# Rows of pairs 3 to 7 and z of tiles 2 to 15 turned by way of a DRAM scratch and VectorE

## The chip, the cores and the metric

The kernel runs on one core of a Trainium2 chip. The metric is the device time of one execution in microseconds. The kernel before takes 263.64 us (median of 3 runs, 263.55 to 263.86). Its engines in the profile's names: PE is TensorE's matmul and PEld its weight load, DVE is VectorE, ACT is ScalarE, POOL is GpSimd, SP is SyncE, which here issues DMAs; SPq is its DMA queue.

## The reference

A gated cross-attention layer and a mixture-of-experts layer with low-rank experts, each behind a layer norm (without weights). x is 2048 x 256, the context 1601 x 256, all float32:

```python
def xattn(x, content):            # one head of 256
    queries, keys, values = x @ Wq.T + bq, content @ Wk.T + bk, content @ Wv.T + bv
    attn = softmax(queries @ keys.T / sqrt(256))
    return (x + attn @ values) @ Wo.T + bo

def ffn(x):                       # 8 experts, rank 64, the best 2
    top_gates, top_idx = top_k(x @ Wg.T + bg, 2)
    h = gelu(einsum('nd,erd->enr', x, W1))            # exact gelu
    eout = 2.0 * einsum('enr,edr->ned', h, W2)
    return sum(softmax(top_gates)[:, :, None] * take(eout, top_idx), axis=1)

x = x + tanh(g_xattn) * xattn(layernorm(x), ctx_1024)
x = x + tanh(g_ffn) * ffn(layernorm(x))
```

## The kernel before, in words

The instruction list of each engine is written out by hand, and nothing reorders it: an engine takes its list from top to bottom and waits at semaphores (`wait_ge`). Helpers such as `scores`, `up` or `normalize_z` append to one engine's list. A product of two float32 operands is three matmuls: each operand is split into a rounded part (`_hi`, made by ScalarE) and the rest (`_lo`, a subtraction on VectorE or GpSimd), and `three` (lines 470 to 472) multiplies hi by hi, hi by lo and lo by hi. So a group of TensorE's matmuls needs both parts of its operands.

**Tiling.** x has 16 tiles of 128 rows, taken in 8 pairs ("groups" g, 256 queries). The context has 13 tiles of keys, taken in 7 pieces of up to two tiles. xn is a pair's normalized rows, z a tile's normalized rows after the attention, ahead of the experts. Both are made with rows on partitions, and the products need features on partitions. In the kernel before TensorE turns them: `transpose_xn` (line 572, four transposes a pair) and `transpose_z` (line 720, two a tile) write PSUM bank T, from which ScalarE takes the rounded part (`xnT_high`, `zT_high`) and VectorE the rest (`xnT_low`, `zT_low`).

**The rounds of pairs.** For g = 2 to 7 TensorE does the scores of pair g and, between their pieces, weighs the values of pair g-2 by its probabilities, then projects pair g (`project`, into bank T). VectorE takes maxima of sets of scores and subtracts them (`set_max`, `less_max`), ScalarE copies scores, takes exponentials and rounds the probabilities (`pT_high`), and GpSimd makes their lo parts (`pT_low`, line 416). SP stacks some rows of the probabilities by two small DMAs a round.

**The tail.** For each tile t: `up(t)` (12 matmuls into banks S, for the hidden units and the router's logits), `route` and `spread_gates` on VectorE (best two, their difference, after ScalarE's tanh the `expert_gate`), `gelu` on ScalarE, `gate_hidden` on GpSimd (line 449: 512 gated hidden units), `transpose_hidden` (line 751, four transposes), `hT_high`, `hT_low`, `down(t)` (12 matmuls) and `finish` (the new row into X). TensorE's list in the steps u = 5 to 13 reads

```python
                up(u)
                transpose_z(u + 1)
                transpose_hidden(u - 1)
                down(u - 2)
```

and VectorE's step (`step2`) reads route(u), zT_low(u + 1), spread_gates(u), hT_low(u - 1), finish(u - 2). The buffers `hid` (gated hidden units) and `zb` (z) lie in `ctx_nat`, and `zT_hi`, `zT_lo`, `hT_hi` and `hT_lo` in `ctxT_hi` and `ctxT_lo`: the trace calls them by those names. In both kernels `S`, `A`, `B`, `T` are PSUM banks, and `sT`, `pT` the scores and probabilities. The moments of z come in batches on GpSimd (`z_moments`, lines 426 to 433); the second batch stands ahead of the first gating. ScalarE loads the table of gelu (line 1077) ahead of the last two roundings of probabilities.

## Time and profile before

| | us |
|---|---|
| median of 3 runs | 263.64 |
| profiled execution, its own time | 263.77 |
| its span (first to last instruction) | 262.0 |
| TensorE's matmuls busy | 256.3 (98%) |
| VectorE, ScalarE, GpSimd busy | 194.3, 152.0, 101.9 |

The profile shows one execution. The granted clock of TensorE was full throughout (1.000). The chain of waits is followed back from the last instruction; 89% of it is work of TensorE, with 2% each for DMA, GpSimd, ScalarE and VectorE. A row's duration for a group of matmuls in the chain is the time that the group holds TensorE; the mean of one in the view by line is longer, since matmuls overlap. All times below are us from the start of the span.

### The profile page before, as it was taken

To read this page: it belongs to the slowest core of one execution; us is meant where nothing else is said; L and a number is where in the kernel's file an instruction comes from. 1 tells how busy PE (TensorE), PEld (TensorE's weight loads), DVE (VectorE), ACT (ScalarE), POOL (GpSimd) and SP (SyncE) were. 2 spreads that over 40 slices of the span, in tenths; PEclk is the share of its full clock that TensorE was granted. 3 is DMA by queue.
4 is the path that set the end of the run, shared out by engine and by line. 5 is a ranking of instruction groups with operands and counts; after the bars stand their busy time and mean duration, and the time that the engine had idled before them with its cause. 6 is when DMAs were issued, how large, how long until landed. Compare 5 with 4: busy or idle time off the path is not lost.

```text
span 262.0 us, 5658 instructions
## 1 busy us (share of the span) xinstructions
PE 256.3 (98%) x2092; PEld 252.5 (96%) x2092; DVE 194.3 (74%) x472; ACT 152.0 (58%) x330; POOL 101.9 (39%) x138
## 2 busy tenths in 40 slices
PE   7899999999999999999999999999999999999995
PEld 6899999999999999999999999999999999999995
DVE  0886597897977985977788578767584496777784
ACT  3464635897566665574665555546594373566541
POOL 1021010473572373365166136237578153322221
PEclk9999999999999999999999999999999999999999
DMA  6770600100000000000000000000000001111112
GB/s 185 258 312 19 144 1 0 34 0 3 10 1 3 10 3 0 13 1 4 10 3 0 7 6 0 3 10 3 1 10 4 0 3 40 43 41 40 44 40 84
DMA packets 8131, 9.11 MB, mean 35 GB/s; under 512 B 3797, under 2 KB 6440, under 8 KB 7848
## 3 DMA queue, kind: packets, MB, share of 16 engines
q1 hardware_dynamic: 7560, 8.75, 10.1%
q8 instruction: 17, 0.28, 0.4%
q10 hardware_dynamic: 544, 0.00, 0.1%
q14 instruction: 10, 0.08, 0.1%
HBM read 5.98 MB, written 2.10 MB: 31 GB/s over the span
## 4 chain that ended last, share of the span: by engine, by line
PE 89%; DMA 2%; POOL 2%; ACT 2%; DVE 2%; SPq 1%; issue 1%; ACTq 0%; POOLq 0%
PE S L470 14%; PE S L471 14%; PE S L472 14%; PE A L470 11%; PE A L472 11%; PE A L471 11%; DMA ctx_nat<-in_ctx 2%; PE B L751 1%; PE T L472 1%; PE T L470 1%; PE T L471 1%; PE T L720 1%; PE A L751 1%; PE T L572 1%; POOL pT_lo L416 1%; DVE max_parts L1231 1%
## 5 line engine op out<-in xcount | busy, mean ns | idle before, releaser
L470 PE MATMUL S<-xnT_hi,KQ_hi 128*128 128x256 f32 (+1 forms) x208 | 59.0, 284 | 0.0
L472 PE MATMUL S<-xnT_hi,KQ_lo 128*128 128x256 f32 (+1 forms) x208 | 58.3, 280 | 0.0
L471 PE MATMUL S<-xnT_lo,KQ_hi 128*128 128x256 f32 (+1 forms) x208 | 58.3, 280 | 0.0
L470 PE MATMUL A<-VO_hi,pT_hi 128*128 128x258 f32 x192 | 55.4, 289 | 0.0
L472 PE MATMUL A<-VO_hi,pT_lo 128*128 128x258 f32 x192 | 54.4, 284 | 0.0
L471 PE MATMUL A<-VO_lo,pT_hi 128*128 128x258 f32 x192 | 54.3, 283 | 0.0
L416 POOL TENSOR_TENSOR pT_lo<-ctx_nat,pT_hi 128x512 fp32r<-128x512 f32 (+1 forms) x28 | 33.9, 1215 | 48.2 <-ACT pT_hi L970 48.1
L416 POOL TENSOR_TENSOR pT_lo<-sT_odd,pT_hi 128x512 fp32r<-128x512 f32 (+1 forms) x28 | 33.9, 1216 | 37.3 <-ACT pT_hi L970 37.2
L470 PEld LDWEIGHTS S<-xnT_hi,KQ_hi 128*128 128x128 f32 (+1 forms) x208 | 38.3, 184 | 0.6 <-issue 0.5
L471 PEld LDWEIGHTS S<-xnT_lo,KQ_hi 128*128 128x128 f32 (+1 forms) x208 | 38.3, 184 | 0.0
L472 PEld LDWEIGHTS S<-xnT_hi,KQ_lo 128*128 128x128 f32 (+1 forms) x208 | 38.3, 184 | 0.0
L471 PEld LDWEIGHTS A<-VO_lo,pT_hi 128*128 128x128 f32 x192 | 36.4, 190 | 0.0
L470 PEld LDWEIGHTS A<-VO_hi,pT_hi 128*128 128x128 f32 x192 | 36.4, 189 | 0.0
L472 PEld LDWEIGHTS A<-VO_hi,pT_lo 128*128 128x128 f32 x192 | 36.2, 189 | 0.0
L1231 DVE TENSOR_REDUCE max_parts<-sT_odd 128x256 f32<-128x1024 f32 (+1 forms) x12 | 26.3, 2203 | 11.3 <-ACT sT_odd L956 11.3
L1231 DVE TENSOR_REDUCE max_parts<-ctx_nat 128x256 f32<-128x1024 f32 (+1 forms) x12 | 26.2, 2190 | 7.8 <-ACT ctx_nat L956 7.8
L449 POOL TENSOR_TENSOR ctx_nat<-ctx_nat,expert_gate 128x512 f32<-128x512 f32 x14 | 14.6, 1044 | 32.1 <-DVE expert_gate L1415 32.1
L956 ACT ACTIVATE ctx_nat<-S 128x512 f32<-128x512 f32 (+1 forms) x28 | 15.5, 564 | 19.8 <-PE S L472 19.6
L956 ACT ACTIVATE sT_odd<-S 128x512 f32<-128x512 f32 (+1 forms) x28 | 15.9, 567 | 18.5 <-PE S L472 18.2
L970 ACT ACTIVATE pT_hi<-sT_odd 128x512 fp32r<-128x512 f32 (+1 forms) x28 | 16.5, 592 | 6.7 <-PE A L472 6.7
L970 ACT ACTIVATE pT_hi<-ctx_nat 128x512 fp32r<-128x512 f32 (+1 forms) x28 | 16.6, 597 | 5.3 <-PE A L472 5.2
L470 PE MATMUL S<-w1T_hi,ctxT_hi 128*128 128x260 f32 x64 | 18.5, 289 | 0.0
(200 smaller groups left out, 643.1 us busy)
## 6 DMA issues: line engine op xcount, KB each, us to landing
X<-in_x SPq DMA_DIRECT2D x2, 1024.0 KB, 10.7
out<-X SPq DMA_DIRECT2D x7, 256.0 KB, 2.0
ctx_nat<-in_ctx SPq DMA_DIRECT2D x2, 512.0 KB, 5.5
ctx_nat<-in_ctx SPq DMA_DIRECT2D x2, 256.0 KB, 3.8
w_kv<-in_L_ffn_W SPq DMA_DIRECT2D x1, 512.0 KB, 3.9
w_out<-in_L_ffn_W SPq DMA_DIRECT2D x2, 256.0 KB, 4.9
pT_lo<-pT_hi SPq DMA_DIRECT2D x8, 63.0 KB
wq<-in_L_xattn_Wq SPq DMA_DIRECT2D x1, 256.0 KB, 4.5
```

Source lines behind the costliest of these rows:

```text
L416: pool.tensor_tensor(piece_part(pT_lo, i), piece_part(sT[g % 2], i), f32(piece_part(pT_hi, i)), ALU.subtract).then_inc(s_pT_lo, 1)
L449: pool.tensor_tensor(hid[:, par], hid[:, par], expert_gate[:, par, :].unsqueeze(2).to_broadcast([P, E, R]), ALU.mult).then_inc(s_gated, 1)
L470: pe.matmul(dst, lhs_hi, rhs_hi, start=first, stop=False)
L471: pe.matmul(dst, lhs_hi, rhs_lo, start=False, stop=False)
L472: return pe.matmul(dst, lhs_lo, rhs_hi, start=False, stop=last)
L572: mm = pe.transpose(xn_bank(g)[:, at:at + P], xn[:, h, dc * P:(dc + 1) * P], ident[:])
L720: mm = pe.transpose(z_bank(t)[:, dc * P:(dc + 1) * P], zb[:, par, dc * P:(dc + 1) * P], ident[:])
L751: mm = pe.transpose(hidden_bank(t)[:, et * P:(et + 1) * P], flat[:, et * P:(et + 1) * P], ident[:])
L956: act.activation(piece_part(sT[g % 2], i), S[slot(g, i) % 4][0:k, 0:len(PIECES[i]) * Q], ACT.Copy).then_inc(s_copy, 1)
L970: act.activation(piece_part(pT_hi, i), piece_part(sT[g % 2], i), ACT.Copy).then_inc(s_pT_hi, 1)
L1231: dve.reduce_max(max_parts[:, s, :], sT[g % 2][:, n0:n1, :].rearrange("p n q -> p q n"), AX_X).then_inc(s_set, 1)
```

## The change

For pairs 3 to 7 `transpose_xn`, `xnT_high` and `xnT_low` go. SP writes the normalized rows to a DRAM scratch (two DMAs a pair, in runs of 128 bytes) and reads them back as blocks (one DMA, in runs of 1 KB) into `wq`, free by then. VectorE turns the blocks (`dve.transpose`, 32 x 32 elements each) into `wq_c`; ScalarE makes the rounded part from it in two copies (`turned_high`) and GpSimd the rest in two subtractions (`turned_low`). z of tiles 2 to 15 goes the same way, one DMA each way for a tile (`write_z`, in runs of 256 bytes, and `read_z`), with the turn in `turn_z`, the copy in `zT_high` and the subtraction in `zT_low`, now on GpSimd. Since features then come in another order (every second one to a chunk), w1, wg and z of tiles 0 and 1 are transposed in the same order, through strided views (`chunk_of_features`). z has four buffers in place of two, and ScalarE normalizes four tiles ahead in place of two. The stores of the output, which followed each other at the end of SP's list, now stand between the transfers of z. The load of the gelu table comes behind the last roundings of probabilities, and `gate_hidden(0)` ahead of the second batch of z moments.

```diff
+        FIRST_TURNED = 3
+        x_blocks = wq[:].rearrange("p h (b a j) -> p h b a j", b=4, a=DC)
+        x_turned = wq_c[:].rearrange("p h (b a i) -> p h b a i", b=4, a=DC)
+        x_scratch = nc.dram_tensor("x_scratch", [GROUPS, 2, 4, P, DC, 32], F32)
...
-        zb = ctx_flat[:, 2 * ER:2 * ER + 2 * D].rearrange("p (b d) -> p b d", b=2)
+        ZB = 4
+        z_end = 2 * ER + ZB * D
+        zb = ctx_flat[:, 2 * ER:z_end].rearrange("p (b d) -> p b d", b=ZB)
+        z_blocks = ctx_flat[:, z_end:z_end + 2 * D].rearrange("p (t b j a) -> p t b a j", t=2, b=4, a=DC)
+        z_turned = ctx_flat[:, z_end + 2 * D:z_end + 4 * D].rearrange("p (t b a i) -> p t b a i", t=2, b=4, a=DC)
+        z_scratch = nc.dram_tensor("z_scratch", [TILES, 4, P, DC * 32], F32)
...
+            def write_x(g):
+
+                sp.wait_ge(s_xn, 2 * g + 2)
+                for h in range(2):
+                    sp.dma_start(x_scratch[g, h].rearrange("q p a j -> p a q j"),
+                                 xn[:, h, :].rearrange("p (a q j) -> p a q j", a=DC, q=4)).then_inc(s_xw, 16)
+
+            def read_x(g):
+
+                if g == FIRST_TURNED:
+                    sp.wait_ge(s_small_mm, 1)
+                else:
+                    sp.wait_ge(s_xturn, turned(g) - 1)
+                sp.wait_ge(s_xw, 32 * turned(g))
+                sp.dma_start(x_blocks.rearrange("p h b a j -> p h (b a j)"),
+                             x_scratch[g].rearrange("h q (i b) a j -> (q i) h (b a j)", b=4)).then_inc(s_xb, 16)
+
...
+                if g + FIRST_TURNED < GROUPS:
+                    write_x(g + FIRST_TURNED)
+                    read_x(g + FIRST_TURNED)
...
+            def write_z(t):
+
+                sp.wait_ge(s_z, t + 1)
+                sp.dma_start(z_scratch[t].rearrange("q p c -> p q c"), zb[:, t % ZB, :].rearrange("p (q c) -> p q c", q=4)
+                             ).then_inc(s_zw[t % 2], 16)
+
+            def read_z(t):
+
+                sp.wait_ge(s_zw[t % 2], 16 * (t // 2))
+                if t >= 4:
+                    sp.wait_ge(s_zturn, t - 3)
+                sp.dma_start(ctx_flat[:, z_end + t % 2 * D:z_end + (t % 2 + 1) * D],
+                             z_scratch[t].rearrange("q (i b) c -> (q i) (b c)", b=4)).then_inc(s_zr[t % 2], 16)
...
+            def store(t):
...
                 sp.wait_ge(s_final, t + 2)
                 sp.dma_start(out_rows[:, t * D:(t + 2) * D], X[:, t * D:(t + 2) * D]).then_inc(s_out, 16)
+
+            write_z(2)
+            for t in range(3, TILES):
+                write_z(t)
+                read_z(t - 1)
+                if t >= 8 and t % 2 == 0:
+                    store(t - 8)
+            read_z(TILES - 1)
+            for t in range(TILES - 8, TILES - 2, 2):
+                store(t)
...
+            def turned_low(g):
+
+                pool.wait_ge(s_xhi, 2 * turned(g))
+                for h in range(2):
+                    pool.tensor_tensor(xnT_part(xnT_lo, g, h), x_turned[:, h], f32(xnT_part(xnT_hi, g, h)),
+                                       ALU.subtract).then_inc(s_xlo, 1)
...
                 for i in range(NP):
+                    if i == 3 and FIRST_TURNED <= g + 2 < GROUPS:
+                        turned_low(g + 2)
                     pT_low(g, i)
                     if i == 2 and g + 3 < GROUPS:
                         x_moments(g + 3)
-            z_moments(TILES - 6, TILES - 2, 2)
...
+            def zT_low(t):
+
+                pool.wait_ge(s_zT_hi, t + 1)
+                pool.tensor_tensor(zT_part(zT_lo, t), z_turned[:, t % 2], f32(zT_part(zT_hi, t)), ALU.subtract
+                                   ).then_inc(s_zT_low, 1)
...
             gate_hidden(0)
+            z_moments(TILES - 6, TILES - 2, 2)
+            zT_low(2)
             gate_hidden(1)
+            zT_low(3)
             gate_hidden(2)
+            zT_low(4)
             z_moments(TILES - 2, TILES, 3)
-            for t in range(3, TILES - 2):
+            gate_hidden(3)
+            for t in range(4, TILES - 2):
+                zT_low(t + 1)
                 gate_hidden(t)
...
             for t in range(TILES - 2, TILES):
+                if t + 1 < TILES:
+                    zT_low(t + 1)
...
                 if i == 0:
-                    pe.wait_ge(s_xnT_hi, g + 1)
-                    pe.wait_ge(s_xnT_lo, g + 1)
+                    if g < FIRST_TURNED:
+                        pe.wait_ge(s_xnT_hi, g + 1)
+                        pe.wait_ge(s_xnT_lo, g + 1)
+                    else:
+                        pe.wait_ge(s_xhi, 2 * turned(g))
+                        pe.wait_ge(s_xlo, 2 * turned(g))
...
                 else:
-                    pe.wait_ge(s_xnT_lo, min(g + 2, GROUPS))
+                    pe.wait_ge(s_xnT_lo, FIRST_TURNED)
...
             def transpose_z(t):
...
+                    mm = pe.transpose(z_bank(t)[:, dc * P:(dc + 1) * P], chunk_of_features(zb[:, t, :], dc), ident[:])
...
 
                 par = t % 2
                 pe.wait_ge(s_zT_hi, t + 1)
-                pe.wait_ge(s_zT_lo, t + 1)
                 if t < 2:
+                    pe.wait_ge(s_zT_lo, t + 1)
                     pe.wait_ge(s_copy, NP * GROUPS)
                 else:
+                    pe.wait_ge(s_zT_low, t - 1)
                     pe.wait_ge(s_gelu, t - 1)
...
                 if g > 2:
                     spread_max(g - 1)
-                    if g + 1 < GROUPS:
-                        transpose_xn(g + 1)
...
                         spread_max(1)
-                        transpose_xn(3)
...
             weigh(GROUPS - 1, 2)
-            transpose_z(2)
...
             weigh(GROUPS - 1, 4)
             transpose_hidden(0)
             weigh(GROUPS - 1, 5)
-            transpose_z(3)
             up(2)
             weigh(GROUPS - 1, 6)
             up(3)
-            transpose_z(4)
             transpose_hidden(1)
             down(0)
             transpose_hidden(2)
             up(4)
             down(1)
-            transpose_z(5)
...
             down(2)
             for u in range(5, TILES - 2):
                 up(u)
-                transpose_z(u + 1)
                 transpose_hidden(u - 1)
                 down(u - 2)
-            transpose_z(last)
             up(last - 1)
...
                 act.wait_ge(ld["x0" if g < GROUPS // 2 else "x1"], 16)
                 act.wait_ge(s_xsh, g + 1)
-                if g >= 1:
+                if 1 <= g <= FIRST_TURNED:
                     act.wait_ge(s_xnT, g)
+                elif g > FIRST_TURNED:
+                    act.wait_ge(s_xw, 32 * turned(g - 1))
...
+
+            def turned_high(g):
+
+                act.wait_ge(s_xturn, turned(g))
+                act.wait_ge(s_proj, g - 1)
+                for h in range(2):
+                    act.activation(xnT_part(xnT_hi, g, h), x_turned[:, h], ACT.Copy).then_inc(s_xhi, 1)
...
+                if t >= ZB + 2:
+                    act.wait_ge(s_zw[t % 2], 16 * ((t - ZB) // 2))
+                elif t >= ZB:
+                    act.wait_ge(s_zT, t - ZB + 1)
+                act.activation(zb[:, t % ZB, :], tile_of(t), ACT.Identity, bias=z_shift[:, t:t + 1],
+                               scale=z_rstd[:, t:t + 1]).then_inc(s_z, 1)
...
+            def zT_high(t):
                 if t >= 2:
-                    act.wait_ge(s_zT, t - 1)
...
+                    act.wait_ge(s_zturn, t - 1)
+                    act.wait_ge(s_up, t - 1)
+                    act.activation(zT_part(zT_hi, t), z_turned[:, t % 2], ACT.Copy).then_inc(s_zT_hi, 1)
...
                     keep_scores(g, i)
                     if i == 3 and g == 2:
-                        xnT_high(g + 1)
...
-                    if i == 3 and 2 < g < GROUPS - 1:
-                        xnT_high(g + 1)
+                    if i == 5 and g < GROUPS - 1:
+                        turned_high(g + 1)
...
             pT_high(g, 0)
+            normalize_z(2)
             exponentials(g, 2)
             pT_high(g, 1)
+            normalize_z(3)
...
             pT_high(g, 3)
-            normalize_z(2)
+            normalize_z(4)
...
             exponentials(g, 6)
-            act.preload_act_table(ACT.Gelu)
             pT_high(g, 5)
             pT_high(g, 6)
+            act.preload_act_table(ACT.Gelu)
...
             gate_of_two(1)
-            normalize_z(3)
+            normalize_z(5)
...
                 gelu(u)
                 gate_of_two(u)
-                if u + 2 < TILES:
-                    normalize_z(u + 2)
...
+            def turn_x(g):
+
+                dve.wait_ge(s_xb, 16 * turned(g))
+                if g > FIRST_TURNED:
+                    dve.wait_ge(s_xhi, 2 * turned(g - 1))
+                    dve.wait_ge(s_xlo, 2 * turned(g - 1))
+                dve.transpose(x_turned.rearrange("p h b a i -> p (h b) a i"),
+                              x_blocks.rearrange("p h b a j -> p (h b) a j")).then_inc(s_xturn, 1)
...
+            def turn_z(t):
+
+                dve.wait_ge(s_zr[t % 2], 16 * (t // 2))
+                if t >= 4:
+                    dve.wait_ge(s_zT_hi, t - 1)
+                    dve.wait_ge(s_zT_low, t - 3)
+                dve.transpose(z_turned[:, t % 2], z_blocks[:, t % 2]).then_inc(s_zturn, 1)
...
-                if g + 1 < GROUPS:
-                    xnT_low(g + 1)
...
                 set_max(g, 1)
+                if g + 1 < GROUPS:
+                    turn_x(g + 1)
...
             attention_out(g - 1)
+            turn_z(2)
...
             spread_gates(0)
-            zT_low(2)
+            turn_z(3)
...
             hT_low(0)
-            zT_low(3)
+            turn_z(4)
...
             z_statistics(GROUPS - 1)
-            zT_low(4)
+            turn_z(5)
...
             spread_gates(4)
-            zT_low(5)
+            turn_z(6)
...
             def step2(u):
                 route(u)
-                zT_low(u + 1)
+                if u + 2 < TILES:
+                    turn_z(u + 2)
...
-            zT_low(last)
```

TensorE's list, one step of the tail. Before, between the last matmul of `up` (S) and the first of `down` (A), T being the transposes of z and B those of the hidden units:

```order
L472 MATMUL S<-w1T_hi,ctxT_lo 128x260
L720 MATMUL T<-ident,ctx_nat 128x128 x2
L751 MATMUL B<-ident,ctx_nat 128x128 x4
L470 MATMUL A<-w2T_hi,ctxT_hi 128x256
L471 MATMUL A<-w2T_lo,ctxT_hi 128x256
```

And now, at the same place:

```order
L568 MATMUL S<-w1T_lo,ctxT_hi 128x260
L569 MATMUL S<-w1T_hi,ctxT_lo 128x260
L852 MATMUL B<-ident,ctx_nat 128x128 x4
L567 MATMUL A<-w2T_hi,ctxT_hi 128x256
L568 MATMUL A<-w2T_lo,ctxT_hi 128x256
```

The two transposes of z are gone, and nothing stands in their place.

GpSimd's list from the last pieces of probabilities on. Before, the second batch of z moments stood between them and the gatings (`expert_gate`):

```order
L416 TENSOR_TENSOR pT_lo<-sT_odd,pT_hi 128x512 x6
L426 TENSOR_SCALAR z_ve<-z_all 128x4
L428 TENSOR_TENSOR z_rstd<-z_ve,minus_half 128x4
L430 TENSOR_SCALAR z_negm<-z_all 128x4
L433 TENSOR_TENSOR z_shift<-z_negm,z_rstd 128x4
L449 TENSOR_TENSOR ctx_nat<-ctx_nat,expert_gate 128x512 x3
```

Now, where `ctxT_lo` is `zT_lo` of tiles 2, 3 and 4:

```order
L491 TENSOR_TENSOR pT_lo<-sT_odd,pT_hi 128x512 x6
L532 TENSOR_TENSOR ctx_nat<-ctx_nat,expert_gate 128x512
L508 TENSOR_SCALAR z_ve<-z_all 128x4
L510 TENSOR_TENSOR z_rstd<-z_ve,minus_half 128x4
L512 TENSOR_SCALAR z_negm<-z_all 128x4
L515 TENSOR_TENSOR z_shift<-z_negm,z_rstd 128x4
L539 TENSOR_TENSOR ctxT_lo<-ctx_nat,ctxT_hi 128x4x64
L532 TENSOR_TENSOR ctx_nat<-ctx_nat,expert_gate 128x512
L539 TENSOR_TENSOR ctxT_lo<-ctx_nat,ctxT_hi 128x4x64
L532 TENSOR_TENSOR ctx_nat<-ctx_nat,expert_gate 128x512
L539 TENSOR_TENSOR ctxT_lo<-ctx_nat,ctxT_hi 128x4x64
```

The first gating has moved ahead of the moments, and each gating but the first of these has the subtraction of another tile's z ahead of it.

SP's list at its end. Before, behind the last stacking of probabilities:

```order
L369 DMA pT_lo<-pT_hi 63x256
L370 DMA pT_hi<-pT_hi 2x256
L375 DMA out<-X 128x512 x7
L378 DMA out<-X 128x256 x2
L66 UNCONDITIONAL_BRANCH
```

Now, a piece of the middle of the tail:

```order
L426 DMA z_scratch<-ctx_nat 128x4x64
L434 DMA ctx_nat<-z_scratch 128x256
L426 DMA z_scratch<-ctx_nat 128x4x64
L434 DMA ctx_nat<-z_scratch 128x256
L440 DMA out<-X 128x512
L426 DMA z_scratch<-ctx_nat 128x4x64
L434 DMA ctx_nat<-z_scratch 128x256
```

The read of a tile stands behind the write of the next tile, and a store of two tiles (L440) comes after every second read.

## Rows read from the trace of the kernel before

**Rows 1.** The page's engines: busy us (share of the span) xinstructions

```profile
PE 256.3 (98%) x2092; PEld 252.5 (96%) x2092; DVE 194.3 (74%) x472; ACT 152.0 (58%) x330; POOL 101.9 (39%) x138
```

**Rows 2.** Waits of PE: waiting group <- what ended it: us, count, longest

```profile
PE B L751 <- POOL ctx_nat L449: 0.4, 1, 0.4
```

**Rows 3.** Pieces of the chain of waits: start us, duration us, work

```profile
142.75 0.44 PE T L572 x4
...
191.29 0.23 PE T L720 x2
...
225.59 0.22 PE T L720 x2
225.81 0.44 PE B L751 x4
...
229.33 0.44 PE A L751 x4
```

**Rows 4.** Lines by form, the transposes into bank T: busy us, mean ns | idle

```profile
L720 PE MATMUL T<-ident,ctx_nat 128*128 128x128 f32 x32 | 6.1, 271 | 0.0
...
L572 PE MATMUL T<-ident,xn 128*128 128x128 f32 x28 | 4.2, 273 | 0.0
```

**Rows 5.** Timelines near 150 us: start us, duration us, engine, line [wait]

```profile
137.59 0.59 ACT L919 ACTIVATE xn<-X,x_shift,x_rstd 128x255 f32<-128x255 f32 x1
...
149.00 0.74 POOL L416 TENSOR_TENSOR pT_lo<-sT_odd,pT_hi 65x256 fp32r<-65x256 f32 x1 [5.09 <-ACT pT_hi L970]
...
149.96 0.69 DVE L1206 TENSOR_TENSOR xnT_lo<-T,xnT_hi 128x512 fp32r<-128x512 f32 x1 [0.59 <-ACT xnT_hi L924]
...
151.54 2.04 DVE L1231 TENSOR_REDUCE max_parts<-ctx_nat 128x256 f32<-128x1024 f32 x1 [0.29 <-ACT ctx_nat L956]
```

**Rows 6.** The page's DMA issues (KB each, us to landing), and SP's timeline

```profile
X<-in_x SPq DMA_DIRECT2D x2, 1024.0 KB, 10.7
...
w_kv<-in_L_ffn_W SPq DMA_DIRECT2D x1, 512.0 KB, 3.9
w_out<-in_L_ffn_W SPq DMA_DIRECT2D x2, 256.0 KB, 4.9
...
out<-X SPq DMA_DIRECT2D x2, 128.0 KB, 2.1
...
24.71 1.14 SPq L353 DMA_DIRECT2D w_out<-in_L_ffn_W  x2
```

**Rows 7.** The chain at the first gating (columns as in rows 3)

```profile
195.04 1.28 ACT L1077
...
197.04 2.57 POOL pT_lo L416 x2
...
201.71 1.00 POOL ctx_nat L449
202.76 0.65 PE B L751 x4
```

**Rows 8.** Timelines of ACT and DVE at tile 0's z (columns as in rows 5)

```profile
189.65 0.36 ACT L1029 ACTIVATE ctxT_hi<-T 128x256 fp32r<-128x256 f32 x1
...
190.05 0.42 DVE L1327 TENSOR_TENSOR ctxT_lo<-T,ctxT_hi 128x256 fp32r<-128x256 f32 x1 [3.10 <-ACT ctxT_hi L1029]
```

**Rows 9.** Timelines of DVE, ACT and POOL in one tail step, from 226 us

```profile
226.32 0.14 DVE L1394 TENSOR_TENSOR top_diff<-top 128x1 f32<-128x1 f32 x1
226.66 0.21 ACT L1095 ACTIVATE top_tanh<-top_diff 128x1 f32<-128x1 f32 x1
226.75 0.61 ACT L1024 ACTIVATE ctx_nat<-X,z_shift,z_rstd 128x256 f32<-128x256 f32 x1
...
227.52 0.17 DVE L1415 TENSOR_TENSOR expert_gate<-gate_two 128x8 f32<-128x8 f32 x1
227.83 1.04 POOL L449 TENSOR_TENSOR ctx_nat<-ctx_nat,expert_gate 128x512 f32<-128x512 f32 x1 [2.47 <-DVE expert_gate L1415]
```

**Rows 10.** DVE's timeline near the first gating (columns as in rows 5)

```profile
198.57 1.08 DVE L1409 TENSOR_TENSOR gate_two<-is_top,top_gate 128x16 f32<-128x16 f32 x1
```

More of the change, by code:

```diff
@@ L215, in flamingo_layer @@
         s_zsh = sem("z_shift_ready")
+        s_zw = [sem(f"z_written_{b}") for b in range(2)]
+        s_zr = [sem(f"z_blocks_read_{b}") for b in range(2)]
+        s_zturn = sem("z_blocks_turned"); s_zT_low = sem("turned_zT_lo_ready")
         s_z = sem("z_ready"); s_zT = sem("z_transposed"); s_zT_hi = sem("zT_hi_ready")
@@ L244, in xn_bank, with xnT_part, turned @@
             return B if g == 0 else T
+        def xnT_part(w, g, h):
+            return w[:, g % 2, :, h * P:(h + 1) * P].rearrange("p a (i b) -> p b a i", b=4)
+        def turned(g):
+            return g - FIRST_TURNED + 1
         def z_bank(t):
@@ L291, in gated_half, with zT_part, chunk_of_features @@
             return units, units, expert_gate[:, t % 2, half].unsqueeze(2).to_broadcast([P, E // 2, R])
+        def zT_part(w, t):
+            return w[:, t % 2].rearrange("p a (i b) -> p b a i", b=4)
+        def chunk_of_features(w, dc):
+            return w.rearrange("p (m a) -> p a m", a=DC)[:, dc]
         def weight_part(dst, w):
@@ L371, in _ @@
                              ).then_inc(s_stack, 16)
-            for t in range(0, TILES - 2, 2):
+                if g + FIRST_TURNED < GROUPS:
[12 more added lines that the diff above has]
+            def store(t):
                 sp.wait_ge(s_final, t + 2)
                 sp.dma_start(out_rows[:, t * D:(t + 2) * D], X[:, t * D:(t + 2) * D]).then_inc(s_out, 16)
+            write_z(2)
[7 more added lines that the diff above has]
+                store(t)
             for t in range(TILES - 2, TILES):
@@ L671, in transpose_weights @@
                     for et in range(ET):
-                        mm = pe.transpose(bank[:, et * P:(et + 1) * P], w1[:, et, w * P:(w + 1) * P], ident[:])
+                        mm = pe.transpose(bank[:, et * P:(et + 1) * P], chunk_of_features(w1[:, et, :], w), ident[:])
                 elif w < 4:
@@ L682, in transpose_weights @@
                     for dc in range(DC):
-                        mm = pe.transpose(bank[:, dc * E:(dc + 1) * E], wg[:, dc * P:(dc + 1) * P], ident[0:E, 0:E])
+                        mm = pe.transpose(bank[:, dc * E:(dc + 1) * E], chunk_of_features(wg[:], dc), ident[0:E, 0:E])
                 mm.then_inc(s_w_mm, 1)
@@ L719, in transpose_z @@
                 for dc in range(DC):
-                    mm = pe.transpose(z_bank(t)[:, dc * P:(dc + 1) * P], zb[:, par, dc * P:(dc + 1) * P], ident[:])
+                    mm = pe.transpose(z_bank(t)[:, dc * P:(dc + 1) * P], chunk_of_features(zb[:, t, :], dc), ident[:])
                 mm.then_inc(s_zT, 1)
@@ L1118, in _ @@
             gate_of_two(2)
-            normalize_z(4)
+            normalize_z(6)
             zT_high(4)
@@ L1123, in _ @@
             gate_of_two(3)
-            normalize_z(5)
+            normalize_z(7)
             hT_high(2)
@@ L1135, in step2 @@
                 gate_of_two(u)
-                if u + 2 < TILES:
-                    normalize_z(u + 2)
+                if u + 4 < TILES:
+                    normalize_z(u + 4)
                 hT_high(u - 1)
```

13 lines of the change are left out of this document (7 added, 6 removed).

## The prediction

> **What bounds the kernel now.** The engine table of the page comes first: TensorE is busy for 256.3 of 262.0 us, while VectorE has 74%, ScalarE 58% and GpSimd 39% [rows 1]. The waits by engine come next. After the loads at the start TensorE's matmuls have one row there, 0.4 us behind GpSimd's gating of the first hidden tile [rows 2]. So an instruction taken from TensorE's list is worth its whole slot, as long as no other engine then becomes late. How near they are is read from the chain of waits and from the timelines of the two places below.
>
> **What is removed from TensorE.** Five groups lose four transposes of xn each (pairs 3 to 7), and 14 tiles lose two transposes of z each. A block of four holds TensorE 0.44 us and one of two 0.22 us [rows 3]. The counts agree with the lines by form: 32 transposes of z and 28 of xn into bank T, of which 28 and 20 go [rows 4]. 5 x 0.44 + 14 x 0.22 = 2.20 + 3.08 = 5.28 us. The strided loads of w1, wg and of z for tiles 0 and 1 keep their count; 14 of them could at most double their 0.11 us (+1.5 us), but stationary loads run beside the matmul before them, so I take nothing.
>
> **The pairs of x.** Each now takes two writes, one read, one turn on VectorE (in place of a subtraction of the same 512 elements), two copies on ScalarE in place of one, and two subtractions more on GpSimd. The normalization of pair 6 ends at 138.2, and VectorE comes to the turn after its second set maximum of that round, at 153.6 [rows 5]: 15.4 us for the trip. The dearest transfer of the whole page, 1 MB of x, lands in 10.7 us, and a load like that of w_kv needs 3.9 us [rows 5, 6]: 14.6 us even so. SP waits for the write before it can issue the next stacking of probabilities, but those are wanted a whole round later. On GpSimd two subtractions of 256 elements are 1.5 us (0.74 us on 65 partitions, [rows 5]) to 2.6 us (two of 512, [rows 7]) a round, on an engine that is idle 61% of the time. Cost: nothing. If the trip took more than 15.4 us, each excess microsecond would be paid five times.
>
> **The first gating.** Before, the chain runs through the gelu table (1.28 us), two pT_lo subtractions to 199.61, the z moments, the gating at 201.71 and the transposes at 202.76 [rows 7]. Without the moments in between, the gating can start when expert_gate is there, more than a microsecond earlier even if two more normalizations of z (0.5 us apart) now stand ahead of it on ScalarE. So the 0.4 us go: -0.4. What is late instead is tile 0: its rounded copy stands behind those two normalizations, 1.0 us later. Today its subtraction ends at 190.47 [rows 8], and the second z transpose waits for it and comes at 191.29 [rows 3], so 0.7 us of the microsecond are covered: +0.3.
>
> **Two places where GpSimd is now in TensorE's way.** zT_lo of tiles 2 to 15 moves from VectorE to GpSimd. In the list it stands for tile 4 behind the gating of tile 2, and for tile 15 behind the gating of tile 13, and both gatings are also what TensorE's transposes just ahead of up(4) and up(15) wait for. Once the gating is done, TensorE has 0.44 us of transposes, GpSimd the subtraction: at least 0.74 us, at most 1.29. I take 0.85, because 256 elements are nearer to the first row, and 0.1 of start: 0.5 us each, +1.0 (bounds +0.8 and +1.9). In the other steps a down (half of the 24 matmuls of a step of 3.30 us, less 0.44: 1.4 us) lies in between and covers it.
>
> **The step of one tile, ten times over.** It lasts 3.52 us now (225.81 to 229.33, [rows 3]) and 3.30 without the transposes of z. Two paths must fit.
> The gating: up of a tile ends at 225.59. expert_gate is ready at 227.69 and the gating ends at 228.87 [rows 9], while its transposes start at 229.33 (0.46 us of slack). Without two pairs of transposes TensorE gets there after four transposes (0.44), a down and the next up (3.30 - 0.44 = 2.86): 225.59 + 0.44 + 2.86 = 228.89. ScalarE is freed of the wait that put the tanh at 226.66, 0.2 us after the difference at 226.46 [rows 9], and wins 0.16. Left over: 228.89 - (228.87 + 0.06 - 0.16) = 0.12 us.
> The trip of z: the normalization ends at 227.36 [rows 9], 0.17 earlier with the tanh, so 227.19. SP issues its write (0.57 us each for the 256-byte runs of w_out, [rows 6]), and behind it the read of the tile before, at 227.76. A 128 KB store lands 2.1 us after its issue, the 512 KB load of w_kv after 3.9 [rows 6]. I take 2.3, nearest the transfer of the same size: 230.06. VectorE comes to that turn at 226.46 + 3.30 = 229.76, so it is 0.3 us late. The turn itself is not in the trace: between 0.35 (a little under the 256-element subtraction, 0.42, [rows 8]) and 0.69 us for 512 elements [rows 5]; I take 0.52, 0.1 more than what it replaces. 0.3 + 0.1 - 0.12 leaves 0.28 us by which the gating comes late. The next up stands ahead of the transposes that wait, so its chain has started in time and the loss falls on every second step: 0.14 us each, ten steps, +1.4. Bounds: nothing, since 3.30 is TensorE's own work (a read of 2.0 us), and, with a read of 3.9, (1.6 + 0.28) / 2 x 10 = +9.4 us.
>
> VectorE's trap, by the Trainium skill (VectorE: DVE Perf Modes, The three transpose paths), is that a plain DMA that transposes by strides is 19 times slower than the transposing hardware path. The rows show 512 KB in 256-byte runs landing within 4.9 us [rows 6], and here the runs are 128 and 256 bytes, the blocks being turned on VectorE. By the rule the trip of z would grow beyond 10 us and the time beyond 290; by the rows it doesn't, and I leave that under 1 in 50.
>
> **The sum.** -5.28 - 0.4 + 0.3 + 1.0 + 1.4 = -2.98. The profiled execution took 263.77 us, 0.13 over the median of the runs: 263.77 - 2.98 = 260.79, or 260.7 beside the median.
>
> **Rivals.**
> *All is hidden.* The read lands in 2.0 us or the turn takes 0.4, and the subtraction 0.74. For it: the slack found above is 0.1 either way, and a GpSimd row has that price. Against it: the trip has no cover, and the turn reads with a stride. 263.64 - 5.28 - 0.4 + 0.3 + 0.8 = 259.1 us.
> *GpSimd and VectorE shut each other out.* One gate_two on VectorE took 1.08 us, where expert_gate, with half its elements, takes 0.17 [rows 9], and it ended with the subtraction that ran on GpSimd [rows 7, 10]. With zT_lo following the gating at 228.87, GpSimd is busy until 229.8 or (at 1.29 us) 230.3, and top_diff, an operation with two inputs in SBUF, is due at 226.32 + 3.30 = 229.62. A hold of 0.2 to 0.7 us, taken as 0.4, is 0.2 us a step: 260.7 + 2.0 = 262.7, less where the two don't meet. Against it: gate_two is the only such row, though gatings and small VectorE operations lie close in every step.
> The Trainium skill (SBUF — State Buffer, SBUF: two separate sides) states this as a lock that whichever of the two starts first holds for its whole instruction. The one row agrees; by the rule every such meeting would cost.
> *The trip through DRAM sets the step (slower).* The place is SP's list in the last 60 us: the read of one tile stands behind the write of the next. Each excess of the read costs 5 us per us (half of it in ten steps), so it decides from 2.3 + 3.0 / 5 = 2.9 us on. For it: the only load of comparable age needs 3.9 us, at four times the size. Against it: the stores need 2.1. With a read of 3.4 us: 260.7 + 5.5 = 266.2 us.
>
> **How the numbers follow.** A measurement of this kernel tells 0.2% (0.5 us) from no change. The forecast has 0.45, its own range being 259.6 to 262.0. All hidden has 0.25, the lock 0.15, the trip 0.15. Faster: 0.45 + 0.25 + 0.09 of the lock = 0.79. Same: 0.06 of the lock and 0.03 of the trip = 0.09. Slower: 0.12, the rest of the trip. The range reaches to the hidden case and half a microsecond beyond, 258.6, and upwards past the lock into the trip, 264.4.
>
> **What would show it.** The line of z transposes with 4 instead of 32, and xn's with 8 into T. No wait of TensorE for the first gating, and two new ones of about 0.5 us for zT_lo on GpSimd ahead of up of tiles 4 and 15. The step in the chain at 3.4 to 3.5 us; at 3.30 the hidden case holds, over 3.6 the trip. On VectorE the turn of z after a wait for a DMA of 0.2 to 0.4 us; if it doesn't wait, the term of 1.4 us is wrong. top_diff at several times its 0.14 us [rows 9] would show the lock. A wait of VectorE ahead of the turn of x would make the whole x part wrong.

## The result

The changed kernel takes 261.65 us (median of 6 runs, 261.28 to 261.86) against 263.85 us before (263.55 to 264.42): a ratio of 0.9913, 95% interval 0.9903 to 0.9924, or 2.3 us less by the ratio (the medians differ by 2.2). Forecast were 260.7 us, with 259.6 to 262.0 for the likeliest case. One profiled execution of the changed kernel took 261.86 us with a span of 260.0 us, against 263.77 and 262.0.

The engines in the profile of the changed kernel (columns as in [rows 1]):

```profile
PE 253.0 (97%) x2044; PEld 247.5 (95%) x2044; DVE 195.0 (75%) x472; ACT 159.2 (61%) x335; POOL 121.8 (47%) x162
```

TensorE has 48 instructions less, as 28 and 20 transposes went, and nearly the same share of the span: its busy time fell by 3.3 us, the span by only 2.0 us. ScalarE gained 7.2 us of work and GpSimd 19.9.

The lines by form of the changed kernel, the new operations and the transposes that are left (columns as in [rows 4], after the bar what ended the idle time before them):

```profile
L539 POOL TENSOR_TENSOR ctxT_lo<-ctx_nat,ctxT_hi 128x256 fp32r<-128x256 f32 x14 | 12.2, 874 | 1.5 <-ACT ctxT_hi L1134 1.5
L498 POOL TENSOR_TENSOR xnT_lo<-wq_c,xnT_hi 128x256 fp32r<-128x256 f32 x10 | 8.7, 894 | 0.2 <-ACT xnT_hi L1021 0.2
L1453 DVE STREAM_TRANSPOSE ctx_nat<-ctx_nat 128x256 f32<-128x256 f32 x14 | 6.2, 443 | 1.4 <-DMA ctx_nat<-z_scratch 1.2
...
L1324 DVE STREAM_TRANSPOSE wq_c<-wq 128x512 f32<-128x512 f32 x5 | 3.6, 718 | 0.0
...
L669 PE MATMUL T<-ident,xn 128*128 128x128 f32 x8 | 1.2, 272 | 0.0
...
L820 PE MATMUL T<-ident,ctx_nat 128*128 128x128 f32 x4 | 0.9, 303 | 0.3 <-DVE ctxT_lo L1445 0.3
```

8 and 4 transposes are left of the 28 and 32 of [rows 4]. A turn of z takes 0.44 us and one of x 0.72 us; before the turn of x VectorE never waited, before that of z for 1.2 us in all, in three turns. The page's DMA issues (columns as in [rows 6]) give the trip:

```profile
z_scratch<-ctx_nat SPq DMA_DIRECT2D x14, 128.0 KB, 2.0
ctx_nat<-z_scratch SPq DMA_DIRECT2D x14, 128.0 KB, 2.2
...
x_scratch<-xn SPq DMA_DIRECT2D x10, 128.0 KB, 2.6
wq<-x_scratch SPq DMA_DIRECT2D x5, 256.0 KB, 2.7
```

The waits of TensorE's matmuls behind other engines (columns as in [rows 2]); what stands ahead of these rows is the start of the kernel:

```profile
PE B L727 <- DVE max_part L1357: 0.5, 2, 0.4
...
PE B L852 <- POOL ctx_nat L532: 0.4, 2, 0.3
PE S L567 <- issue: 0.4, 2, 0.2
...
PE T L820 <- DVE ctxT_lo L1445: 0.3, 1, 0.3
```

The first of these is new and was not forecast: its larger wait, 0.35 us, is in the round of pair 2, the other, 0.19 us, in the round of pair 6. The second is the gating, now in two steps of the tail, and no longer at the first gating [rows 2]. The third stands ahead of up(4) and up(15), and the fourth is the wait at tile 0. A matmul's modelled duration covers part of an idle stretch, so stretches read from start to start are longer: 0.52 us in the round of pair 2, 0.49 at tile 0.

The chain, the transposes of hidden units in nine steps of the tail (columns as in [rows 3]):

```profile
217.38 0.44 PE B L852 x4
...
220.67 0.53 PE A L852 x4
...
224.07 0.60 PE B L852 x4
...
227.53 0.52 PE A L852 x4
...
248.39 0.44 PE A L852 x4
```

217.38 to 248.39 are nine steps of 3.45 us; one step took 3.52 before [rows 3]. So of the 0.22 us that a step gave up, 0.07 arrived.

### The profile page after: what moved, and what is told of

Its sections match the earlier page's. It is cut to its first block, busy times and chain, and to the rows that moved or that the text cites. A ratio compares the mean times of both kernels' runs of the same rounds, so it can differ in the third digit from the quotient of the medians.

```text
span 260.0 us, 5665 instructions
## 1 busy us (share of the span) xinstructions
PE 253.0 (97%) x2044; PEld 247.5 (95%) x2044; DVE 195.0 (75%) x472; ACT 159.2 (61%) x335; POOL 121.8 (47%) x162
## 4 chain that ended last, share of the span: by engine, by line
PE 76%; DVE 5%; POOL 5%; DMA 4%; ACT 4%; issue 3%; SPq 1%; ACTq 0%; POOLq 0%; DVEq 0%
PE S L567 13%; PE S L569 13%; PE S L568 13%; PE A L567 8%; PE A L569 8%; PE A L568 8%; POOL pT_lo L491 3%; DMA ctx_nat<-in_ctx 3%; DVE max_parts L1349 2%; DMA ctx_nat<-z_scratch 2%; ACT ctx_nat L1127 1%; PE B L852 1%; PE T L567 1%; PE T L569 1%; PE T L568 1%
## 5 line engine op out<-in xcount | busy, mean ns | idle before, releaser
L1196 ACT ACTIVATE ctx_nat<-S 128x256 f32<-128x256 f32 x32 | 10.6, 383 | 18.9 <-DVE logits L1513 18.9
```

The costliest lines, as they stand in the source:

```text
L1196: ins = act.activation(hid[:, t % 2].rearrange("p (b e) r -> p b (e r)", b=2)[:, b, :], S[2 * (t % 2) + b][:, 0:ER // 2], ACT.Gelu)
```

## The experiments

Theory: TensorE's list lost what was forecast, and 2 to 3 us of it come back as waits at several places: ScalarE's copies in the round of pair 2, tile 0, the trip of z in the tail, and the subtractions on GpSimd. Rivals: x is free and everything is lost in the tail; or GpSimd and VectorE shut each other out there. All ratios are to the kernel before, run beside them, and gains against the changed kernel are differences of two ratios; 0.001 is 0.26 us.

**The part on x alone** (xn of pairs 3 to 7 as changed, all of z as before). Against the kernel before:

```diff
-                    if g + 1 < GROUPS:
-                        transpose_xn(g + 1)
...
+                    write_x(g + FIRST_TURNED)
+                    read_x(g + FIRST_TURNED)
...
+                if g + 1 < GROUPS:
+                    turn_x(g + 1)
```

> Only the part on x: pairs 3 to 7 go through DRAM, z is transposed by TensorE as before. Theory: the five blocks of transposes give back 2.2 us, and 0.5 us of it is lost in the round of pair 2, where TensorE sits idle 0.5 us ahead of the transposes of the maximum; that round's last copy of scores on ScalarE is 0.3 us late behind the two rounded copies of xn. So 1.7 us less than before, about 262.1 us. Rival: the x part is free as predicted and the whole shortfall of the change is in the tail: 2.2 us less, about 261.6 us.

262.10 us, ratio 0.9930 (0.9917 to 0.9944): 1.85 us less. The interval, 1.5 to 2.2 us, holds the theory and just reaches the rival; the trace has 0.51 us of idle TensorE in the round of pair 2, as the theory says. **The part on z alone** (with the gelu table and the first gating):

```diff
-                transpose_z(u + 1)
...
+                write_z(t)
+                read_z(t - 1)
...
-                zT_low(u + 1)
+                if u + 2 < TILES:
+                    turn_z(u + 2)
```

> Only the part on z (with the later gelu table and the first gating sooner); xn is transposed by TensorE as before. Theory: the removed transposes of z are worth 3.1 us and the first gating 0.6 us, against 0.5 us at tile 0, 0.7 us at the two waits for GpSimd and some 2 us in the steps of the tail: 0.4 to 0.6 us less than before, about 263.3 us. Rival (x is free, all the shortfall in the tail): no gain, about 263.8 us.

263.62 us, ratio 0.9989 (0.9980 to 0.9998): 0.3 us less, between the theory's 0.4 to 0.6 and the rival's nothing. The two add up to 2.15 us, the whole change is 2.3: within intervals of 0.2 to 0.4 us the one shows no effect on the other. The x part delivers all but a few tenths of its 2.20 us; the z part, with 3.08 us of transposes and the first gating, nearly nothing.

**The first gating alone**, on the kernel before:

```diff
 # GpSimd
-z_moments(TILES - 6, TILES - 2, 2)
 gate_hidden(0)
+z_moments(TILES - 6, TILES - 2, 2)
 # ScalarE
-act.preload_act_table(ACT.Gelu)
 pT_high(g, 5)
 pT_high(g, 6)
+act.preload_act_table(ACT.Gelu)
```

> The kernel before with only the gelu table behind the last roundings of probabilities and the first gating ahead of the second batch of z moments. Theory: TensorE's idle 0.6 us ahead of the first transposes of hidden units goes, and nothing else moves: 0.4 to 0.6 us less than before, about 263.3 us. Rival: the moments that now stand behind the gating, and the table behind the roundings, are paid later by the normalization of the last tiles or by the gelu of tile 0: no gain, 263.8 us.

263.28 us, ratio 0.9977 (0.9967 to 0.9987): 0.6 us less. The stretch goes whole, and nothing is paid elsewhere. By the medians this reordering alone is worth more than the whole z part with it inside: the detour of z as it stands costs at least about what its transposes gave.

**The copies of xn one place later:**

```diff
-                    if i == 5 and g < GROUPS - 1:
+                    if i == (6 if g == 2 else 5) and g < GROUPS - 1:
                         turned_high(g + 1)
```

> The changed kernel with the two rounded copies of xn for pair 3 one place later in ScalarE's list, behind the last copy of scores of pair 2. Theory: the idle 0.5 us of TensorE ahead of the transposes of the maximum of pair 2 goes, about 261.2 us (0.45 us under the changed kernel). Rival: the idle time comes from the turn on VectorE (0.72 us behind the second set maximum), which stays: 261.65 us as the changed kernel.

260.87 us, ratio 0.9880 (0.9865 to 0.9895): 0.9 us less than the changed kernel. Timelines of the round of pair 2 (columns as in [rows 5]); first the changed kernel:

```profile
71.55 1.15 ACT L1021 ACTIVATE xnT_hi<-wq_c 128x256 fp32r<-128x256 f32 x2 [0.92 <-DVE wq_c L1324]
72.47 0.65 ACT L1057 ACTIVATE ctx_nat<-S 128x512 f32<-128x512 f32 x1
73.15 2.59 DVE L1349 TENSOR_REDUCE max_parts<-ctx_nat 128x256 f32<-128x1280 f32 x1 [0.47 <-ACT ctx_nat L1057]
...
76.88 0.44 PE L727 MATMUL B<-ident,max_part 128*128 128x128 f32 x2 [0.35 <-DVE max_part L1357]
```

and with the copies later:

```profile
72.03 0.60 ACT L1057 ACTIVATE ctx_nat<-S 128x512 f32<-128x512 f32 x1 [1.21 <-PE S L569]
...
72.75 2.52 DVE L1349 TENSOR_REDUCE max_parts<-ctx_nat 128x256 f32<-128x1280 f32 x1
...
73.57 1.14 ACT L1021 ACTIVATE xnT_hi<-wq_c 128x256 fp32r<-128x256 f32 x2
```

In the changed kernel ScalarE waits 0.92 us for the turn, does the two copies, and only then keeps the last scores of pair 2, for which VectorE's last maximum waits 0.47 us and TensorE's transposes 0.35 us more. With the copies behind it the maximum waits for nothing, and TensorE's transposes of that round don't wait either. Busy time of TensorE by stretch (us, PE busy, clock, DMA share, GB/s), the changed kernel and then this one:

```profile
73.00:95.00 22.00, 21.64 (x183) 1.00 0.13 29
```

```profile
73.00:95.00 22.00, 22.00 (x188) 1.00 0.13 29
```

That settles the place. The gain is larger than the 0.52 us of the stretch, and than the 0.45 us expected. In this run's trace VectorE also waits less for z in the tail, 0.7 us in place of 1.2; whether the one brings the other was not tried.

**Tile 0's copy sooner:**

```diff
-            normalize_z(3)
             zT_high(0)
+            normalize_z(3)
```

> The changed kernel with the rounded copy of z of tile 0 ahead of the normalization of tile 3 on ScalarE. Theory: the copy comes 0.5 us sooner and the idle 0.49 us ahead of the transposes of z of tile 1 goes nearly whole: 0.4 us less than the changed kernel, about 261.25 us. Rival: the time is taken back at up(0) or at the first gating, which waits for the same engines: 261.65 us.

261.01 us, ratio 0.9889 (0.9874 to 0.9905): 0.6 us less than the changed kernel, 0.4 expected. One normalization between was the cause, and it is not taken back at up(0).

**The read of z behind its own write:**

```diff
-            write_z(2)
-            for t in range(3, TILES):
+            for t in range(2, TILES):
                 write_z(t)
-                read_z(t - 1)
+                read_z(t)
...
-            read_z(TILES - 1)
```

> The changed kernel with the read of each tile's z directly behind its own write (SP waits for that write to land) and not behind the next tile's write. The read is issued some 1.5 us sooner. Theory (the trip of z ends the wait in some of the steps): TensorE's idle stretches of 0.3, 0.3, 0.1, 0.1, 0.3 and 0.4 us ahead of up and of the transposes of hidden units go, 1.0 to 1.4 us less than the changed kernel, about 260.4 us. Rival 1 (GpSimd and VectorE shut each other out, or the gating chain itself is the limit): the turn waits for no DMA any more, but TensorE idles as before, 261.4 to 261.7 us. Rival 2: SP stands at the waits, so stores and the next writes come late, no gain.

260.60 us, ratio 0.9871 (0.9856 to 0.9887): 1.1 us less than the changed kernel, as the theory has it. The chain of the changed kernel in the step that lost most:

```profile
231.98 0.60 ACT ctx_nat L1127
232.59 0.37 SPq L426
233.06 2.72 DMA ctx_nat<-z_scratch
235.81 0.45 DVE ctx_nat L1453
...
237.07 1.06 POOL ctx_nat L532
238.17 0.65 PE B L852 x4
```

The normalization of one tile ends at 232.58, its write is issued, and only then, at 233.06, the read of the tile before, which lands 2.7 us later; the turn, the gates, the gating and TensorE's transposes follow. With the read behind its own write VectorE waits for no read of z at all, and the chain of that kernel shows nine steps of 3.34 us (216.81 to 246.87) in place of 3.45:

```profile
216.81 0.44 PE B L850 x4
...
246.87 0.53 PE A L850 x4
```

**The read held back:**

```diff
                 write_z(t)
+                sp.wait_ge(s_zw[t % 2], 16 * (t // 2))
                 read_z(t - 1)
```

> The changed kernel with the read of a tile's z held back until the next tile's write has landed, about 1.6 us later than now (2.0 us from issue to landing, 0.4 of it gone by today). The prediction's price is half of the delay in each of ten steps: 8 us more by it; from the loop of two steps in the trace (normalization, write, read, turn, routing, gelu, normalization two tiles on: about 6.5 us against 6.8 of TensorE's two steps) 6.5 us more. So 268 to 270 us. Rival (the trip is covered in most steps and the idle stretches have another cause): under 2 us more, below 263.7 us.

267.45 us, ratio 1.0132 (1.0116 to 1.0147): 5.8 us more than the changed kernel. In SP's timeline the read comes 1.97 us after the write's issue instead of 0.46, so it is 1.5 us later, and the waits of VectorE read

```profile
DVE ctx_nat L1454 <- DMA ctx_nat<-z_scratch: 8.7, 10, 1.6
```

The price is 3.9 us per us of delay; the prediction had 5 (half of the delay in ten steps), and the time stayed just under the 268 to 270 us expected here. Both runs on the read, one each way, move the time the way the trip's theory says, the sooner read by the size expected and the later one by a little less, and rule out that the trip is covered.

**The two places, first try:** the subtraction for tile 4 ahead of the gating of tile 2 on GpSimd, that for tile 15 on VectorE.

```diff
             gate_hidden(1)
             zT_low(3)
-            gate_hidden(2)
             zT_low(4)
+            gate_hidden(2)
...
-                if t + 1 < TILES:
-                    zT_low(t + 1)
...
+            dve.wait_ge(s_zT_hi, TILES)
+            dve.tensor_tensor(zT_part(zT_lo, last), z_turned[:, last % 2], f32(zT_part(zT_hi, last)), ALU.subtract
+                              ).then_inc(s_zT_lo, 1)
             route(last - 1)
```

> The changed kernel with the subtraction for tile 4 ahead of the gating of tile 2 on GpSimd, and that for tile 15 on VectorE, ahead of the routing of tile 14. Theory: the two idle stretches ahead of up(4) and up(15), 0.36 and 0.35 us, go: 0.6 to 0.7 us less than the changed kernel, about 261.0 us. Rival: what is gained at tile 4 is waited for two tiles later at the transposes of tile 3 (bound there by VectorE's turn), so that only the place at tile 15 counts: 0.35 us, 261.3 us.

261.62 us, ratio 0.9910 (0.9896 to 0.9923): no gain that the intervals tell, where theory and rival had 0.6 and 0.35 us. up(4) and up(15) don't wait any more, but other places do: the transposes of tile 2 start 0.29 us late behind the gating (read from start to start; they did not wait before), those of the last tile 0.27 us late, and the step of the tail that lost most lost 0.59 us in place of 0.45. Timelines of GpSimd and VectorE at tile 4:

```profile
206.56 0.87 POOL L539 TENSOR_TENSOR ctxT_lo<-ctx_nat,ctxT_hi 128x256 fp32r<-128x256 f32 x1 [2.51 <-ACT ctxT_hi L1132]
206.86 0.59 DVE L1526 SCALAR_TENSOR_TENSOR top_gate<-half_signs,top_tanh,halves 128x2 f32<-128x2 f32 x1
```

top_gate, an operation on 2 elements that takes 0.21 us at most places, ended at 207.45, just as the subtraction did (207.43). expert_gate and the gating of tile 2 came later by it. That is the second rival at work, in one place.

**Three edits together** (copies later, tile 0, read behind its own write):

> The changed kernel with three edits together: the copies of xn for pair 3 one place later, the read of z directly behind its own write, and the copy of z of tile 0 ahead of the normalization of tile 3. Theory (three separate causes, at three places): the gains against the changed kernel add up, 0.5 to 0.8 + 1.1 + 0.6 = 2.2 to 2.5 us, so 4.4 to 4.7 us less than before, 259.3 to 259.6 us. Rival: they take the same time away (the copies' run gained 0.8 us where 0.5 us of idle time went, so part of it would be the tail's), and together give 1.7 us, 260.0 us.

259.46 us, ratio 0.9836 (0.9822 to 0.9849): 2.0 us less than the changed kernel and 4.4 less than before, by the median the fastest kernel of this case. The time lies in the theory's 259.3 to 259.6 us, the gain of 2.0 between the theory's 2.2 and the rival's 1.7. The single gains were 0.9 + 0.6 + 1.1 = 2.6: a part of them may be shared, but each has an interval of 0.4 us to either side, and the runs don't tell it.

**And both subtractions on VectorE**, tile 4's behind the gates of tile 2:

```diff
 # GpSimd
             gate_hidden(2)
-            zT_low(4)
...
-                if t + 1 < TILES:
-                    zT_low(t + 1)
...
 # VectorE
             spread_gates(2)
+            turned_zT_low(4)
             z_statistics(GROUPS - 1)
...
+            turned_zT_low(last)
             route(last - 1)
```

> The kernel of run three, and the subtractions for z of tiles 4 and 15 on VectorE in place of GpSimd (tile 4 behind the gates of tile 2, tile 15 ahead of the routing of tile 14). In run two_places the subtraction of tile 4 on GpSimd (206.56 to 207.43) held VectorE's top_gate 0.59 us where 0.21 us is usual, and that of tile 15 on VectorE took 0.77 us and ended 0.44 us after the gating on GpSimd. Theory (the two engines shut each other out): on VectorE the place at tile 4 is free of it, its 0.36 us go, those at tile 15 go partly: 0.4 to 0.6 us less than run three. Rival (two_places gained nothing because the place at tile 4 is bound by the turn that waits for a DMA): the same gain by chance of the sooner read; then two_places' late gating of tile 2 stands here too, at 0.3 us, and the run is within 0.2 us of run three.

260.19 us, ratio 0.9862 (0.9847 to 0.9877): 0.7 us slower than the three edits, against both expectations. Timelines at tile 4:

```profile
206.61 0.62 DVE L1449 TENSOR_TENSOR ctxT_lo<-ctx_nat,ctxT_hi 128x256 fp32r<-128x256 f32 x1
206.84 1.29 POOL L534 TENSOR_TENSOR ctx_nat<-ctx_nat,expert_gate 128x512 f32<-128x512 f32 x1 [3.57 <-DVE expert_gate L1547]
```

Now VectorE started first, and the gating beside it took 1.29 us where 1.04 is usual, with the rest of VectorE's list half a microsecond later. By the Trainium skill (SBUF — State Buffer, SBUF: two separate sides) a VectorE operation with two inputs in SBUF and a GpSimd operation that reads SBUF share a pair of ports, and whichever starts first keeps it for its whole instruction. The two runs agree that the later one is held: +0.38 us for VectorE in the one, +0.25 us for GpSimd in the other. But the meeting is not the whole loss. From the transposes of hidden units of tile 0 to those of tile 4 TensorE took 16.19 us, and 15.75 in the run of the three edits: 0.13 of these 0.44 us are there at tile 2, behind the longer gating; the rest comes at tiles 3 and 4, and VectorE's list holds 0.62 us more work ahead of them. No run separates the two.

**Tile 4 without a meeting:** the three edits, the subtraction ahead of the gating, and ScalarE's copy of tile 4 ahead of the normalization of tile 6.

```diff
-            normalize_z(6)
             zT_high(4)
+            normalize_z(6)
```

> The kernel of run three, the subtraction of tile 4 on GpSimd ahead of the gating of tile 2, and the rounded copy of tile 4 on ScalarE ahead of the normalization of tile 6, so that the subtraction comes 0.5 us sooner than in run two_places and should be over when VectorE's top_gate of tile 2 starts. Theory (two_places gained nothing at tile 4 because the subtraction held top_gate): top_gate takes its usual 0.21 us, the gating of tile 2 is on time and TensorE's idle 0.35 us ahead of up(4) goes: 0.3 us less than run three, 259.1 us, ratio about 0.9824. Rival (the place is worth nothing, since the next wait, 0.39 us behind the transposes of tile 3, takes over what it gives): as run three, 0.9836.

259.56 us, ratio 0.9838 (0.9824 to 0.9851): the same as the three edits, as the rival said, though the interval just reaches the theory's 0.9824. The trace decides: top_gate took 0.21 us, the subtraction was over at 206.06 and up(4) did not wait, and yet the transposes of tile 4 began 15.67 us behind those of tile 0, 15.75 in the run of the three edits. So 0.08 of the 0.35 us arrived. The chain of this kernel says why:

```profile
208.72 0.60 DVE ctxT_lo L1547
...
210.32 0.68 DVE ctxT_lo L1547
211.01 0.15 DVE logits L1511 x2
...
211.18 0.62 ACT ctx_nat L1194 x2
...
211.89 0.47 ACT ctx_nat L1125
212.38 0.64 ACT ctxT_hi L1132
213.02 0.26 ACT ctxT_hi L1207
213.35 0.67 ACT ctxT_hi L1132
214.08 0.36 PE S L565
```

From 205 to 211 the chain runs through VectorE's list almost without a gap, then through ScalarE's gelu of tile 4, a normalization and three copies, to up(5). Over tiles 2 to 5 these two engines are the limit, and what TensorE wins ahead of up(4) it waits for at tile 3 and up(5).

The profiled execution of this kernel was the slowest of its five (260.03 us), and its trace has one wait that the three edits' has not: the read of the last tile's z landed 4.28 us after its issue, the turn waited 0.64 us for it, and TensorE stood idle for 0.71 us ahead of the transposes just before up(15). Even behind its own write the trip has little to spare.

## Why the prediction came out as it did

The direction and the size held (2.3 us less, 3.0 forecast), by a sum in which several terms were off. Two costs that it did not have, 0.52 and 0.6 us, are partly offset by terms that came out better than forecast; that the time lies in the range of the likeliest case is partly luck.

- **Removed transposes, -5.28.** The counts agree. The strided loads of w1, wg and z, taken at nothing, cost about 0.2 us. First the kernel before, then the changed one (by form):

```profile
L672 PEld LDWEIGHTS S<-ident,w_kv 128*128 128x128 f32 x8 | 0.9, 140 | 0.0
```

```profile
L773 PEld LDWEIGHTS S<-ident,w_kv 128*128 128x128 f32 x8 | 1.1, 207 | 0.0
```

  A load of w1 took 207 ns in place of 140. Running beside matmuls hides most of it: four transposes of w1 hold TensorE 0.40 us in place of 0.36 (twice), the two of wg 0.33 in place of 0.21.
- **The pairs of x, nothing.** This step failed. The trip was priced rightly (no wait of VectorE before any turn of x, so the 15.4 us were ample), and so was GpSimd, but ScalarE's second copy was named without asking what stands behind the pair of copies in its list: the last copy of scores, on which TensorE's transposes of the maximum depend. In the round of pair 2 that cost 0.52 us, as the run with the copies later shows. In the round of pair 6 TensorE's wait for the maximum grew from 0.24 to 0.35 us (start to start); there the copy of scores waits for TensorE itself, and ScalarE's copies are done.
- **The first gating, -0.4.** 0.6 alone. The row of the waits [rows 2] understates a stretch by the matmul's modelled tail: from start to start it was 0.58.
- **Tile 0, +0.3.** The mechanism held, the size was 0.49 us in the trace and 0.6 in the run, the same within the intervals. The 0.7 us of cover were too many: in the timeline of the kernel before the transposes start at 191.13, 0.66 us behind the subtraction, and 0.16 of that is needed in any case (in the changed kernel the subtraction ends at 189.81 and the transposes start at 189.97).
- **The two waits for zT_lo, +1.0.** Both are there, 0.36 and 0.35 us in the trace, together below the lower bound of 0.8. At tile 4:

```profile
208.83 0.88 POOL L539 TENSOR_TENSOR ctxT_lo<-ctx_nat,ctxT_hi 128x256 fp32r<-128x256 f32 x1
...
209.81 0.36 PE L567 MATMUL S<-w1T_hi,ctxT_hi 128*128 128x260 f32 x1 [0.20 <-issue]
```

  The view names no releaser, but the subtraction ends at 209.71. It took 0.88 us, near the 0.85 forecast, but GpSimd began it with the gating's end, where the sum had added 0.1 us, and TensorE's transposes began 0.13 us behind that end (209.01 against 208.88), which it had left out. And at tile 4 removing the wait gains next to nothing, as the last run shows: the prediction had not seen that VectorE and ScalarE set the pace there. At tile 15 both tries put the subtraction on VectorE and met GpSimd's gating, and the last tile's transposes then waited; what that place is worth stays open.
- **The step of the tail, +1.4.** 3.45 - 3.30 = 0.15 us a step against 0.14 forecast, with the read landing 2.2 us after its issue (2.3 taken) and the turn at 0.44 (0.52 taken). That the means agree is partly luck. VectorE waited for a read in three turns, 0.56, 0.30 and 0.35 us, not in each, and the last two carry most of the loss: TensorE stood idle for 0.32 and 0.45 us in two of the nine steps. Without any such wait, in the run with the read behind its own write, a step still takes 3.34 us, so 0.04 of the 0.15 are not the read's. What the sum did not have is the same wait at tile 5, ahead of the ten steps: the 0.56 us, which with ScalarE's list cost TensorE 0.6 us ahead of the transposes of tile 3 and of up(5). The price per microsecond, 5 us, measured 3.9.
- **The rivals.** The trip through DRAM is what the tail loses to, but at 2.2 us it stays below the point of 2.9 from which it would have turned the sign. The lock of GpSimd and VectorE is real, and it is not what the changed kernel loses to. In the steps of the tail top_diff took 0.36 us once beside a zT_low, in place of 0.14 [rows 9]. Ahead of them, at tiles 0 and 1, two top_diff took 1.13 and 0.64 us beside pT_lo and a top_gate 0.93 beside the first gating; TensorE had no idle stretch of over 0.1 us from 190.2 to 209.7:

```profile
194.94 1.13 DVE L1521 TENSOR_TENSOR top_diff<-top 128x1 f32<-128x1 f32 x1
...
198.48 0.93 DVE L1528 SCALAR_TENSOR_TENSOR top_gate<-half_signs,top_tanh,halves 128x2 f32<-128x2 f32 x1
...
238.07 0.89 POOL L539 TENSOR_TENSOR ctxT_lo<-ctx_nat,ctxT_hi 128x256 fp32r<-128x256 f32 x1
...
238.61 0.36 DVE L1521 TENSOR_TENSOR top_diff<-top 128x1 f32<-128x1 f32 x1
```

- **Strided writes.** 128 KB in runs of 128 bytes landed in 2.6 us, far below 10. This is no test of the Trainium skill's rule (VectorE: DVE Perf Modes, The three transpose paths): it is stated for a large innermost stride at the destination, a condition that the prediction left out, and the innermost runs of these writes are contiguous.

Put together from the trace: -5.28 - 0.58 + 0.52 + 0.49 + 0.71 + 0.6 + 9 x 0.15 = -2.2. With the 0.2 us of the strided loads and the 0.1 in the round of pair 6 it is -1.9; the span shrank by 2.0.

## What to carry to other kernels

When an instruction moves to an engine with time to spare, look at what stands behind it in that engine's list, not at its busy share: two short copies ahead of one that TensorE's next step needs cost half a microsecond on an engine that is 39% idle. When a detour is put in a loop, find the order of its two halves in the issuing queue; issuing the read behind its own write, and not a step later, was worth half of what the whole change brought. And a wait that is seen in the trace is worth its length only if nothing else is due there: at tile 4, 0.08 of 0.35 us arrived.

## What the runs showed of the hardware

A transpose of blocks on VectorE costs about what the subtraction from PSUM of the same size did, 0.44 us against 0.42 [rows 8] for 256 and 0.72 against 0.69 [rows 5] for 512 elements a partition, though it reads and writes in steps. A meeting of GpSimd and VectorE lengthens the later of the two, in both directions: a 0.21 us operation to 0.59, a 1.04 us gating to 1.29. The small operations on VectorE ended with GpSimd's; the gating went on 0.9 us after VectorE's. In the timelines this shows as a longer operation and not as a wait. A strided weight load took 207 ns in place of 140, and little of that reached the matmuls. And a store, or a small load, of 128 KB took 2.0 to 2.2 us from issue to landing whether its runs were 256 bytes or 1 KB, and 2.6 us in runs of 128 bytes.
